# Half-group units behind the recurrence, the attention residual on VectorE, and roots by logarithm and exponential

### What does this kernel compute?

```python
def layernorm(x):                       # over the last axis, eps 1e-5
    return (x - mean(x)) / sqrt(var(x) + 1e-5)

x = layernorm(x + L0(x))                # edge attention: project, gather by src/dst, softmax by source, @ W_out
# L1: two graph convolutions, then four sweeps of an LSTM over windows of p = 1..4 nodes
h = relu(adj @ (x @ Wg0 + bg0))
h = relu(adj @ (h @ Wg1 + bg1))
for p in range(1, 5):
    last = lstm_last(Wih[p-1], Whh[p-1], ..., windows(h, p))
    h[:, p-1::p] = last
x = layernorm(x + h)
# L2: h = relu(x @ w1_loop + adj @ (x @ w1_neigh) + b1), then h2 likewise with w2, b2
x = layernorm(x + (x + relu(conv(h))) * 0.5)
# L3: causal attention with an additive mask
q, k, v = split(x @ Wqkv)
s = where(causal, q @ k.T / sqrt(128) + adj, -1e30)
x = layernorm(x + (softmax(s) @ v) @ Wo)
```

### What was edited?

Everything behind the recurrent stage works on four units of two batches. One bank takes a unit's transposes in one half and its products with adj in the other, and one eviction keeps both. The additive mask, split into a high and a low part, is written by two float32r matmuls. Probabilities stay unscaled; VectorE scales the attention result by the inverse sum and adds x3 while it takes it out of PSUM into SBUF, instead of TensorE writing x3 under the result. Roots are exp(-0.5 ln(var + eps)) on ScalarE from one table set, but for group 0 of the second norm, which stays a power on GpSimd. GpSimd takes three times x2, half of the third norm's outputs and the first group's results. In the first norm group 1 is normalised on ScalarE, and VectorE takes one eviction of each of two convolutions. KEEP_WARM, the number of warming matmuls before the first layer norm, goes from 9 to 6, and two warming matmuls behind the convolutions are gone.

```diff
-KEEP_WARM = 9
+KEEP_WARM = 6
...
+        def turn_bank(g, h):
+            return bank(g, h)
+
+        def work_bank(g, h):
+            return bank(g, 2 + h)
+
...
+            pool.wait_ge(S["var_ok"], 1)
+            nc.gpsimd.tensor_tensor(rstd[:, 1, 0, :], var_eps[:], mhalf[:], ALU.pow).then_inc(S["powered_ok"], 1)
+
+            def three_x2(g, h):
+                pool.wait_ge(S["x2_ok"], 2 * half_number(g, h))
+                nc.gpsimd.tensor_scalar(one_half(x2_three[:, g, :], h), one_half(x2[:, g, :], h), 3.0, None,
+                                        ALU.mult).then_inc(S["x2w_ok"], 1)
+
+            def other_x3(g):
+                pool.wait_ge(S["rstd_ok"], 4 + half_number(g, 1))
+                for b in range(GRP // 2, GRP):
+                    nc.gpsimd.tensor_scalar(tile(x3[:, g, :], b), tile(u_s[:, g, :], b), moments[:, 2, g, b, 0:1],
+                                            rstd[:, 2, g, b:b + 1], ALU.subtract, ALU.mult).then_inc(S["x3p_ok"], 1)
+
+            def first_results(h):
+                pool.wait_ge(S["rstd_ok"], 8 + half_number(0, h))
+                for b in range(2 * h, 2 * h + 2):
+                    nc.gpsimd.tensor_scalar(tile(o_s[:, 0, :], b), tile(r4[:, 0, :], b), moments[:, 3, 0, b, 0:1],
+                                            rstd[:, 3, 0, b:b + 1], ALU.subtract, ALU.mult).then_inc(S["outp_ok"], 1)
+
+            three_x2(0, 0)
+            three_x2(0, 1)
+            three_x2(1, 0)
+            three_x2(1, 1)
+            other_x3(0)
+            other_x3(1)
+            first_results(0)
+            first_results(1)
...
-            def turn_and_spread(g):
-                if g == 1:
-                    pe.wait_ge(S["w3_ok"], 1)
-                mm(bank(g, 3), one_rows[:], per_group_row(rb_rows[:, 2, :]), start=True, stop=False,
+            mm(turn_bank(0, 1)[:, 0:P], wqT, wkT, start=True, stop=True)
+            mm(turn_bank(0, 1)[:, P:2 * P], wvT, wo, start=True, stop=True).then_inc(S["w3_mm"], 1)
+
+
+            def turn_and_spread(g, h):
+                for b in range(2):
+                    pe.wait_ge(S["x2_ok"], 2 * half_number(g, h) + b - 1)
+                    part = tile(one_half(x2[:, g, :], h), b)
+                    nc.tensor.transpose(tile(turn_bank(g, h), b), part, ident[:])
+                    m = mm(tile(turn_bank(g, h), 2 + b), part, adjT, start=True, stop=True)
+                m.then_inc(S["turned_mm"], 1)
...
-            def mask_under_scores(g):
-                mm(bank(g, 2), ident[:], per_group_row(mask[:]), start=True, stop=False, skip_group_check=True)
-
-
-            def turn(g):
-                transposes(bank(g, 0), x3[:, g, :], "x3_ok", g).then_inc(S["x3T_mm"], 1)
-
-            def attention_queries(g):
-                pe.wait_ge(S["x3T_ok"], g + 1)
-                mm(bank(g, 1), w3T[:, 0, :], x3T[:, g, :], start=True, stop=True).then_inc(S["q3_mm"], 1)
-
-            def attention_scores(g):
-                pe.wait_ge(S["q3_ok"], g + 1)
-                for b in range(GRP):
-                    m = mm(tile(bank(g, 2), b), tile(q3[:, g, :], b), tile(x3T[:, g, :], b), start=False, stop=True,
-                           skip_group_check=True)
+            def mask_under_scores(g, h):
+                for part in (mask_hi, mask_lo):
+                    mm(turn_bank(g, h)[:, HALF:BANK], ident_r[:],
+                       part[:].rearrange("p (o n) -> p o n", o=1).broadcast_to([P, 2, P]),
+                       start=part is mask_hi, stop=False, skip_group_check=True)
+
+            def turn(g, h):
+                for b in range(2):
+                    pe.wait_ge(S[("x3v_ok", "x3p_ok")[h]], 2 * g + b + 1)
+                    m = nc.tensor.transpose(tile(work_bank(g, h), b), tile(x3[:, g, :], 2 * h + b), ident[:])
+                m.then_inc(S["x3T_mm"], 1)
+
+            def attention_queries(g, h):
+                pe.wait_ge(S["x3T_ok"], half_number(g, h))
+                mm(work_bank(g, h)[:, HALF:BANK], w3T[:, 0, :], one_half(x3T[:, g, :], h), start=True,
+                   stop=True).then_inc(S["q3_mm"], 1)
+
+            def attention_scores(g, h):
+                pe.wait_ge(S["q3_ok"], half_number(g, h))
+                for b in range(2):
+                    m = mm(tile(turn_bank(g, h), 2 + b), tile(q3[:, g, :], 2 * h + b), tile(x3T[:, g, :], 2 * h + b),
+                           start=False, stop=True, skip_group_check=True)
                 m.then_inc(S["sc_mm"], 1)
 
-            def attention_values(g):
-                project(bank(g, 3), x3T[:, g, :], w3T[:, 1, :]).then_inc(S["v3_mm"], 1)
-
-            def x3_under_result(g, first, n):
-                if result_bank(g, first) == 3:
-                    pe.wait_ge(S["v3_ok"], g + 1)
-                mm(bank(g, result_bank(g, first))[:, first * P:(first + n) * P], ident[:],
-                   x3[:, g, first * P:(first + n) * P], start=True, stop=False, skip_group_check=True)
-
-            def turn_probabilities(g):
-                transposes(bank(g, 0), p3[:, g, :], "pn_ok", g).then_inc(S["pT_mm"], 1)
-
-            def attend(g):
-                pe.wait_ge(S["pT_ok"], g + 1)
-                pe.wait_ge(S["v3_ok"], g + 1)
-                for b in range(GRP):
-                    m = mm(result_tile(g, b), tile(pT[:, g, :], b), tile(v3[:, g, :], b), start=False, stop=True,
-                           skip_group_check=True)
+            def attention_values(g, h):
+                for b in range(2):
+                    m = mm(tile(work_bank(g, h), b), tile(x3T[:, g, :], 2 * h + b), w3T[:, 1, :],
+                           start=True, stop=True)
+                m.then_inc(S["v3_mm"], 1)
+
+            def turn_probabilities(g, h):
+                pe.wait_ge(S["v3_ok"], half_number(g, h))
+                for b in range(2):
+                    pe.wait_ge(S["p_ok"], 2 * half_number(g, h) + b - 1)
+                    m = nc.tensor.transpose(tile(work_bank(g, h), 2 + b), tile(p3[:, g, :], 2 * h + b), ident[:])
+                m.then_inc(S["pT_mm"], 1)
+
+            def attend(g, h):
+                pe.wait_ge(S["pT_ok"], half_number(g, h))
+                for b in range(2):
+                    m = mm(tile(turn_bank(g, h), b), tile(pT[:, g, :], 2 * h + b), tile(v3[:, g, :], 2 * h + b),
+                           start=True, stop=True)
                 m.then_inc(S["zz_mm"], 1)
 
 
             with_h(1)
-            turn_and_spread(0)
-            conv1(0)
-            turn_and_spread(1)
-            conv2_neighbours(0)
-            conv1(1)
-            conv2_loop(0)
-            conv2_neighbours(1)
-            conv2_spread(0)
-            conv2_loop(1)
-            conv2_spread(1)
-            mask_under_scores(0)
-            mask_under_scores(1)
-            keep_warm(2, bank(1, 0))
-            turn(0)
-            attention_queries(0)
-            turn(1)
-            attention_scores(0)
-            attention_queries(1)
-            attention_values(0)
-            attention_scores(1)
-            attention_values(1)
-            x3_under_result(0, 0, GRP)
-            turn_probabilities(0)
-            x3_under_result(1, 0, GRP // 2)
-            attend(0)
-            turn_probabilities(1)
-            x3_under_result(1, GRP // 2, GRP // 2)
-            attend(1)
...
+            attention_scores(0, 0)
+            attention_values(0, 0)
+            turn(1, 0)
+            attention_scores(0, 1)
+            attention_values(0, 1)
+            attention_queries(1, 0)
+            turn_probabilities(0, 0)
+            mask_under_scores(1, 0)
+            turn(1, 1)
+            attention_scores(1, 0)
+            attention_values(1, 0)
+            attention_queries(1, 1)
+            attend(0, 0)
+            mask_under_scores(1, 1)
+            turn_probabilities(0, 1)
+            attention_scores(1, 1)
+            turn_probabilities(1, 0)
+            attention_values(1, 1)
+            attend(0, 1)
+            attend(1, 0)
+            turn_probabilities(1, 1)
+            attend(1, 1)
...
+            load_set("natural_log_exp_and_others")
...
+            def inverse_root(j, g, n, of=slice(0, GRP)):
+
+                act.wait_ge(S["mv_ok"], n + (1 if j else 0))
+                activation(log_var[:, j, g, of], moments[:, j, g, of, 1], ACT.Ln,
+                           bias=ln_eps[:, 0:1] if j == 2 else ln_eps[:, 1:2]).then_inc(S["root_ok"], 1)
+                act.wait_ge(S["root_ok"], n)
+                activation(rstd[:, j, g, of], log_var[:, j, g, of], ACT.Exp, scale=-0.5).then_inc(S["rstd_ok"], 1)
+
+            inverse_root(0, 0, 1)
+            inverse_root(0, 1, 2)
+            act.wait_ge(S["x1shift_ok"], 1)
+            for b in range(GRP):
+                activation(tile(x1[:, 1, :], b), tile(bank(1, 1), b), ACT.Identity, bias=x1_shift[:, b:b + 1],
+                           scale=rstd[:, 0, 1, b:b + 1]).then_inc(S["x1s_ok"], 1)
+            act.wait_ge(S["ax1_mm"], 2)
```

(264 more changed lines are left out.)

260 lines of the change are left out of this document (103 added, 157 removed).

### What did one profiled run look like?

One profiled execution on the slowest core, in us unless ns is written; L12 is line 12 of the kernel. 1 busy time (PEld: TensorE's weight loads), 2 busy tenths in 40 slices (PEclk: granted clock), 3 DMA queues, 4 the chain that ended last, 5 costly groups with the idle time before them and its releaser, 6 DMA issues.

```text
span 118.3 us, 1823 instructions; the slowest of 8 cores (117.3 to 118.3 us)
## 1 busy us (share of the span) xinstructions
PE 107.4 (91%) x647; PEld 82.9 (70%) x647; DVE 69.8 (59%) x245; ACT 66.7 (56%) x166; POOL 16.6 (14%) x42
## 2 busy tenths in 40 slices
PE   6999989999899998999899989998899997999910
PEld 2398767795795456889899979986847853585700
DVE  0853984999900155263767475567972088679670
ACT  4047975040266797566768767864335363657671
POOL 6945400003300036100000000003030000000000
PEclk9999999999999999999999999999999999999996
DMA  4799970000000000000000000000000000000013
GB/s 80 181 313 301 326 252 0 0 3 0 0 6 0 0 3 0 0 0 0 0 6 0 0 0 0 0 6 0 3 0 0 0 0 0 0 6 0 0 51 126
DMA packets 2312, 4.91 MB, mean 42 GB/s; under 512 B 512, under 2 KB 896, under 8 KB 2304
## 3 DMA queue, kind: packets, MB, share of 16 engines
q1 hardware_dynamic: 2016, 4.74, 13.0%
q10 hardware_dynamic: 288, 0.07, 0.3%
HBM read 4.28 MB, written 0.52 MB: 41 GB/s over the span
## 4 chain that ended last, share of the span: by engine, by line
PE 58%; DVE 24%; ACT 12%; issue 2%; ACTq 0%; DVEq 0%
PE ps L589 20%; PE ps L408 10%; PE ps L420 4%; DVE stats L1018 4%; ACT gate_t L810 4%; DVE wv L983 2%; PE ps L700 2%; DVE moments L1021 2%; PE ps L467 2%; PE ps L680 2%; ACT tanh_c L819 2%; PE ps L429 2%; PE ps L611 2%; PE ps L651 2%; PE ps L579 2%
## 5 line engine op out<-in xcount | busy, mean ns | idle before, releaser
L810 ACT ACTIVATE gate_t<-ps,gate_bias 128x128 f32<-128x128 f32 (+3 forms) x72 | 25.3, 421 | 5.0 <-PE ps L589 4.5
L589 PE MATMUL ps<-hid,lw 128*128 128x128 f32 (+2 forms) x96 | 15.2, 307 | 0.5 <-DVE hid L1076 0.4
L589 PEld LDWEIGHTS ps<-hid,lw 128*128 128x128 f32 x96 | 13.4, 191 | 1.5 <-DVE hid L1076 1.1
L589 PE MATMUL ps<-h_all,lw 128*128 128x256 f32 (+1 forms) x40 | 11.9, 450 | 0.0
L377 POOL TENSOR_TENSOR rstd<-var_eps,mhalf 128x4 f32<-128x4 f32 x4 | 4.1, 1016 | 52.4 <-DVE var_eps L1026 52.4
L589 PEld LDWEIGHTS ps<-h_all,lw 128*128 128x128 f32 x40 | 7.5, 188 | 4.5 <-issue 3.3
L819 ACT ACTIVATE tanh_c<-gate_t 128x128 f32<-128x128 f32 (+2 forms) x18 | 6.2, 344 | 7.1 <-DVE gate_t L1066 6.2
L1058 DVE SCALAR_TENSOR_TENSOR gate_t<-gate_t 128x512 f32<-128x512 f32 (+3 forms) x8 | 3.7, 457 | 10.3 <-ACT gate_t L810 10.3
L420 PE MATMUL ps<-warm 128*128 128x512 bf16 x23 | 8.0, 511 | 1.1 <-DVE warm L912 1.1
L589 PE MATMUL ps<-h_quads,lw 128*128 128x128 f32 x60 | 7.9, 278 | 0.5 <-DVE h_quads L1076 0.5
L589 PEld LDWEIGHTS ps<-h_quads,lw 128*128 128x128 f32 x60 | 7.2, 192 | 0.9 <-DVE h_quads L1076 0.9
(11 more groups left out here) (198 smaller groups left out, 208.4 us busy)
## 6 DMA issues: line engine op xcount, KB each, us to landing
lw<-lstm_w SPq DMA_DIRECT2D x3, 512.0 KB, 10.5
wl<-late SPq DMA_DIRECT2D x1, 704.0 KB, 9.8
xT<-xt SPq DMA_DIRECT2D x2, 256.0 KB, 4.6
x<-xn SPq DMA_DIRECT2D x1, 512.0 KB, 6.9
out<-o_s SPq DMA_DIRECT2D x2, 256.0 KB, 2.1
we<-early SPq DMA_DIRECT2D x1, 256.0 KB, 4.8
lw<-lstm_w SPq DMA_DIRECT2D x1, 256.0 KB, 7.2
rb<-row_bias SPq DMA_DIRECT2D x1, 192.0 KB, 5.9
```

The source lines that it names most:

```text
L589: m = mm(gate_at(k, g, q), lw[:, mat, q, :], h, start=opens and opens_bank(k, q), stop=True, skip_group_check=True)
L810: m = activation(gate_out(k, g, q), gate_at(k, g, q), ACT.Tanh, scale=0.5 if p == 1 else 0.25, bias=gate_bias[:, p - 1, q:q + 1])
```

### What were the times without the change?

| | before |
|---|---|
| median of 3 runs | 119.93 us |
| profiled execution, its own time | 120.21 us |
| its span (slowest core) | 118.3 us |
| TensorE busy | 107.4 us (91%) |
| VectorE busy | 69.8 us (59%) |
| ScalarE busy | 66.7 us (56%) |
| GpSimd busy | 16.6 us (14%) |
| chain that ended last | PE 58%, DVE 24%, ACT 12%, issue 2% |
| product of the last recurrent output begins | 83.22 us |
| last attention product ends | 112.74 us |

### Did it help?

New time over old: 0.9513, so faster.

The changed kernel takes 114.4 us (114.35 to 114.48) beside 120.0 us of the kernel before on the same chip: ratio 0.9513, 95% interval 0.9487 to 0.954, faster by 5.6 us. One execution of the kernel with the float32 mask, at 128.38 us, is left out as a slow one, since one die's cores took up to 126.6 us at a granted clock of 0.82.

A forecast was written before the change was run, and what follows sets the result against it. The tail was taken as bound by TensorE first, then by a chain handing whole groups between engines. Terms -1.3, -1.5, -2.0, +0.5, +0.2, -0.3 and +0.4 gave -4.0: from 119.9 to 115.9 us, between 114.0 and 118.2.

The forecast's parts named there:

- a table load: In the tail, between the root and the kept queries: removing this 1.28 us load was to give -1.3 us.
- halved links: Attention's chain: with units of two batches, scores, probability eviction and last product each take about half; -2.0 us.
- 3.1 us less matmul work: TensorE in the tail: about 3.1 us of matmul saved through residual and mask, of which -1.5 us was credited.
- the 0.6 of warming: TensorE: the part of the saved matmul work, about 3.1 us, that was warming matmuls.
- The estimate for the mask itself: Attention mask on TensorE: going from float32 to float32r matmuls was to save half of 1.9 us.
- VectorE was to be as full as TensorE: Tail behind 83 us: VectorE was to have some 24 us of work, TensorE some 22.
- The extra starts: VectorE in the tail: each eviction pays its start twice with small units, charged at +0.4 us.
- The end, +0.5: Behind the last attention product: addition, statistics, logarithm and exponential make the end 0.5 us longer.
- The prediction's 2.6 for the kernel before: Behind the last attention product: the 2.6 us said to have sufficed for the end before the change.
- The load behind the recurrence, +0.2: Start of the tail: a table load placed behind the recurrence costs perhaps 0.2 us.
- the first norm, -0.3: First layer norm, ahead of the recurrence: dropping a wait for GpSimd gives 0.3 us.
- The other side: Tail: engines wait at every small step, GpSimd's third-norm half is late, VectorE grows to 32 us: 121 us; slower had chance 0.07.

### Why was the prediction right in its direction and wrong in its terms?

The prediction was 115.9 us, within 114.0 to 118.2; the kernel takes 114.4. It forecast -4.0 us and measured is -5.6. The way was right, and so was the main mechanism, small units that fill each other's waits. Several terms were mis-sized, and that the sum is no further off is in part luck: a table load counted about 1 us too high stands against halved links counted more than 1 us too low.

**The main cause is the overlap that units of two batches give in attention, together with the scaling of the probabilities and the residual moved from in front of TensorE's products to behind them; each is worth little without the other.** With every instruction of the change kept, but whole-group order and hand-overs from the attention scores on, the kernel took 118.88 us, 4.5 more than 114.4. The last attention product then ended 6.4 us behind the last score, as in the kernel before (6.3), where the change needs 3.0. With the units kept, but the probabilities scaled on VectorE ahead of their transposes and x3 written by TensorE, it took 118.08 us, 3.7 more. The two overlap: they add to more than the whole 5.6. In whole groups the residual on VectorE was a loss: with it the kernel before took 121.65 us, beside 119.91 with only its roots by logarithm. The rest of the change (units in the convolutions and norms, the mask, the shorter warming, the work on GpSimd) was not run by itself; together with the residual on VectorE, in whole-group order from the scores on, it is the 1.1 us between 120.0 and 118.88.

**A table load of 1.28 us on the chain of waits was counted in full.** This step was wrong. With all three loads gone from the tail and one put behind the recurrence, the kernel before took 119.91 us for 120.19, ratio 0.9972: 0.3 us. The load delayed the queries, but TensorE's own list held the second group's transposes in front of the scores until 0.2 us before the queries were there. A chain names one releaser per step; a second path nearly as long lay right beside it. In the Trainium skill, page "ScalarE: Activation LUTs", section "What ACT_TABLE_LOAD costs", a switch of sets costs 1283 ns and a drain, 2.66 us together; the trace of the kernel before shows the 1.28 us of the load, and 1.31 us from the end of the root (100.49) to the first instruction behind the load (101.80). Page and trace agree on the load and differ on the drain, of which this trace shows nothing; the measurement decides. The same page's section "Table sets: the hidden batching unit" names one set that holds both ln and exp; in this case's change that set serves the roots and the softmax, and its one load in the tail runs right behind the recurrence (82.58 to 83.86 us).

**Halved links were put at -2.0 us.** The mechanism was right and the size too small. From the last score to the last attention product it was 6.32 us and is 3.00, so -3.3; to the end of the chain it was 9.23 and is 6.32, although the addition is new in it. With whole-group order and hand-overs the latter was 10.5. The links themselves are not quite halved (products 1.17 to 0.72 us, eviction 0.60 to 0.38); more comes from the work of other units, which TensorE now does ahead of the last score (it is busy 2.5 us behind it, and was 5.8).

**Of 3.1 us less matmul work 1.5 was credited.** The x3 products (2.2 us) and half the mask (0.95) make 3.1 already, so the 0.6 of warming comes on top. Between the product of the last recurrent output and the last attention product, TensorE's busy time fell by 4.7 us (28.10 to 23.44) and its idle time from 1.4 to 0.5. Part of the busy time before was filler (warming, x3) in places where it waited anyway, so work and wait cannot be parted there. What added matmul costs in the changed kernel was measured on the mask, near the limit of what the executions resolve: with 0.8 us more it was 0.4 to 0.5 slower. The estimate for the mask itself, half of 1.9 us, held: 1.72 became 0.95.

**VectorE was to be as full as TensorE, at 24 us.** This step was wrong. It is busy 21.0 us in the tail and TensorE 23.4. Beside the scaling, VectorE lost four tiles of the third norm to GpSimd (1.0 us) and the reciprocals of the roots (0.7), which the prediction does not name. The extra starts are real, as the values, the maxima and the sums of the third norm went from 4.1 to 5.0 us on VectorE, but the 0.4 charged for them is not visible in the time: up to the last score TensorE waits once, some 0.24 us, and not for VectorE.

**The end, +0.5.** About right: from the last attention product to the end of the chain it is 3.3 us now and was 2.9 before (110.20 less 106.88, 115.65 less 112.74), so +0.4. The prediction's 2.6 for the kernel before is 0.3 short.

**The load behind the recurrence, +0.2, and the first norm, -0.3.** The load left no gap on TensorE, which waits for nothing from 82.94 us to the transpose that waits for GpSimd at 100.87. The first norm's stretch, from its statistics to the first recurrent product, went from 11.38 to 10.94 us (26.98 to 38.36, 27.11 to 38.05). The tail of the kernels with the new first norm began 0.6 us earlier in the mean, so 0.3 was rather low. Neither was run by itself.

**The other side** was that the engines wait for each other at every small step, GpSimd's half of the third norm comes late, and VectorE's 24 us grow to 32, for 121 us. Only traces of this are there. TensorE waits 0.46 us for the last transposed probabilities, and GpSimd's tile holds up one transpose: the pair of transposes took 0.46 us, and 0.22 in the kernel with its mask in float32, where nothing waited.

### What carries over to other kernels?

When a dependent chain of several engines ends a kernel, cut the unit and interleave the units in every engine's list; then see which step stands between an engine and the one that it feeds, and move that one behind (here the softmax's scaling, to where the result leaves PSUM). A move like that was a loss at the coarse unit here (1.7 us slower) and a gain at the fine one (3.7 us), so judge the two together. Before crediting a link on the chain in full, ask what else the released engine had in front of that instruction: it may be a path only 0.2 us shorter.

### What did the runs show of the hardware that was not expected?

GpSimd took 0.79 us for a tile that VectorE takes in 0.33 (subtract and multiply, 128x128, SBUF to SBUF):

```profile
L414 POOL TENSOR_SCALAR x<-u_s,moments,rstd 128x128 f32<-128x128 f32 x4 | 3.1, 792 | 8.5 <-ACT rstd L887 8.5
```

```profile
L1123 DVE TENSOR_SCALAR x<-u_s,moments,rstd 128x128 f32<-128x128 f32 x4 | 1.2, 332 | 0.0
```

It costs little here, as most of it runs beside the chain; one transpose on TensorE waited for it, some 0.24 us. No run had these tiles on VectorE. The Trainium skill, page "GPSIMD Engine Reference", section "Engine selection", calls operations with one input about line-rate on GpSimd; in this trace, with two scalars per partition, they are 2.4 times as long, and the measurement decides.

A root by logarithm and exponential costs 0.29 and 0.20 us on ScalarE in the kernel after, where the power on GpSimd took 1.04.
